# A new order of work on ScalarE, VectorE and GpSimd between the weight stages and the pairs, and in each pair of tiles

## The diff under test

It changes the order of the lists of all engines but SyncE's. In a pair, ScalarE makes the preparations of C22 and C12 and the snapshot of C11 ahead of the square of the next tile b; the other two preparations follow the square. GpSimd issues its load of the next tile b after all four `sum_3` of a pair, not after two. Ahead of the pairs: GpSimd masks the pieces 0 and 3 of W and VectorE the other six (before: 0 to 3 and 4 to 7); the loads of x tiles 4 and 5 come after all the loads of W; the row sums of tile 5 have bank 5 (before: 6) and wait for the final of F1, not F2; two small products stand inside other products than before; and VectorE's list is in another order.

```diff
--- before.py
+++ after.py
@@ -23,6 +23,8 @@
 NQ = 8
 NSTD = 6
 NP = (RC - NSTD) // 2
+POOL_MASKS = (0, 3)
+VECTOR_MASKS = (1, 2, 4, 5, 6, 7)
 BL = 2048
 
 
@@ -236,8 +238,8 @@
         small_no = {n: k for k, n in enumerate(small_list)}
 
 
-        sum_list = ["q0", "x0", "x1", "q1", "x2", "q2", "x3", "q3", "q4", "x4", "q5"]
-        sum_list += [("S1", 0), "x5", "q7", ("S4", 0), "q6"]
+        sum_list = ["q0", "x0", "x1", "q1", "x2", "x3", "q2", "q3", "q4", "x4", "x5", "q5"]
+        sum_list += [("S1", 0), "q7", ("S4", 0), "q6"]
         for p in range(1, NP):
             sum_list += [("S1", p), f"q{tile_b(p)}", ("S4", p), f"q{tile_a(p)}"]
         sum_no = {n: k + 1 for k, n in enumerate(sum_list)}
@@ -334,7 +336,7 @@
         out_no = {u: k + 1 for k, u in enumerate(out_list)}
 
         def xs_bank(i):
-            return ps[(6, 6, 6, 6, 3, 6)[i]]
+            return ps[(6, 6, 6, 6, 3, 5)[i]]
 
         def tensor_program(t):
             def y_product(i):
@@ -352,6 +354,10 @@
                                  start=(c == 0), stop=(c == SC - 1))
                     if i == 2 and c == 18:
                         group_product(0)
+                    elif i == 4 and c == 8:
+                        w_total()
+                    elif i == 5 and c == 8:
+                        group_product(2)
                 m.then_inc(prod, 1)
 
             def x_sums(i):
@@ -365,7 +371,7 @@
                 if i == 4:
                     t.wait_ge(fin, fin_no["Y", 3])
                 elif i == 5:
-                    t.wait_ge(fin, fin_no["F", 2])
+                    t.wait_ge(fin, fin_no["F", 1])
                 for h in range(8):
                     at = 32 * (h % 4)
                     m = t.matmul(xs_bank(i)[at:at + 32, :], oneb[:, 0:32],
@@ -381,8 +387,6 @@
                 for c in range(SC):
                     m = t.matmul(bank(("F", i))[:, :], xchunk(i, c), WmT32[:, c, :],
                                  start=(c == 0), stop=(c == SC - 1))
-                    if i == 4 and c == 24:
-                        group_product(2)
                 m.then_inc(prod, 1)
 
             def small_free(name):
@@ -480,7 +484,7 @@
                 if p == 0:
                     t.wait_ge(fin, fin_no["F", 4])
                 elif p == 1:
-                    t.wait_ge(fin, fin_no["F", 1])
+                    t.wait_ge(s_sum, sum_no["x5"])
                 else:
                     t.wait_ge(fin, fin_no["C12", p - 2])
                 t.wait_ge(s_op, 3 * p + 1)
@@ -549,10 +553,10 @@
             y_product(3)
             for c in range(SC):
                 if c % 4 == 0:
-                    if c < 16:
-                        t.wait_ge(w_mask, c // 4 + 1)
+                    if c // 4 in POOL_MASKS:
+                        t.wait_ge(w_mask, POOL_MASKS.index(c // 4) + 1)
                     else:
-                        t.wait_ge(w_mask_v, c // 4 - 3)
+                        t.wait_ge(w_mask_v, VECTOR_MASKS.index(c // 4) + 1)
                 for i in range(4):
                     if c == 0:
                         if i == 2:
@@ -568,7 +572,6 @@
             w_sums()
             x_sums(4)
             y_product(4)
-            w_total()
             x_sums(5)
             f_product(4)
             y_product(5)
@@ -613,8 +616,8 @@
             def w_combine(k):
                 m = AW4[:, 1, :, :]
                 if k == 0:
-                    v.wait_ge(w_mask, 4)
-                    v.wait_ge(w_mask_v, 4)
+                    v.wait_ge(w_mask, 2)
+                    v.wait_ge(w_mask_v, 6)
                     v.tensor_tensor(T1[:, 1, :, :], m[:, 0:HC, HS:TS], m[:, 0:HC, 0:HS],
                                     ALU.subtract).then_inc(tw_op, 1)
                 elif k == 1:
@@ -742,10 +745,12 @@
             square_stat(1)
             std_x_stat(2)
             group_chain(0)
+            std_x_stat(3)
             final(("Y", 0))
+            final(("Y", 1))
             square_stat(2)
-            final(("Y", 1))
-            std_x_stat(3)
+            w_mask_piece(1)
+            w_mask_piece(2)
             square_stat(3)
             w_mask_piece(4)
             group_chain(1)
@@ -754,19 +759,19 @@
             final(("Y", 3))
             w_mask_piece(6)
             w_mask_piece(7)
+            w_combine(0)
             square_stat(4)
-            w_combine(0)
+            w_combine(1)
             final(("F", 0))
             final(("F", 1))
             std_x_stat(4)
-            final(("F", 2))
-            final(("F", 3))
-            w_combine(1)
             w_combine(2)
+            std_x_stat(5)
             square_stat(5)
             sum_1(0)
             pair_x_stat(0, "S1")
-            std_x_stat(5)
+            final(("F", 2))
+            final(("F", 3))
             group_chain(2)
             square_stat(tile_b(0))
             sum_2(0)
@@ -776,13 +781,14 @@
             final(("F", 4))
             square_stat(tile_a(0))
             final(("Y", 5))
-            combine_3(0)
-            final(("F", 5))
-            combine_3(1)
             for p in range(NP):
                 if p > 0:
                     final(("C11", p - 1))
                 group_chain(group_of(p))
+                if p == 0:
+                    combine_3(0)
+                    combine_3(1)
+                    final(("F", 5))
                 if p + 1 < NP:
                     sum_1(p + 1)
                     pair_x_stat(p + 1, "S1")
@@ -886,11 +892,11 @@
             gelu(("Y", 0))
             gelu(("Y", 1))
             square(3)
-            square(4)
             prepare(("Y", 2))
             prepare(("Y", 3))
             gelu(("Y", 2))
             gelu(("Y", 3))
+            square(4)
             column_sums_w()
             column_sums_w_total()
             prepare(("F", 0))
@@ -909,11 +915,13 @@
             for p in range(NP):
                 if p > 0:
                     gelu(("C11", p - 1))
+                prepare(("C22", p))
+                prepare(("C12", p))
+                snapshot(("C11", p))
                 if p + 1 < NP:
                     square(tile_b(p + 1))
-                snapshot(("C11", p))
-                for k in ("C22", "C12", "C11", "C21"):
-                    prepare((k, p))
+                prepare(("C11", p))
+                prepare(("C21", p))
                 if p > 0:
                     gelu(("C21", p - 1))
                 snapshot(("C12", p))
@@ -974,8 +982,10 @@
                 g_.tensor_tensor(st(g, 4), st(g, 2), stt[:, 32:34], ALU.pow).then_inc(rs_set, 1)
 
             def mask_load(q):
-                if q >= 6:
-                    g_.wait_ge(w_mask, q - 5)
+                if q == 6:
+                    g_.wait_ge(w_mask, 1)
+                elif q == 7:
+                    g_.wait_ge(w_mask_v, 1)
                 g_.dma_start(out=fms(q), in_=fm_in[q, :, :]).then_inc(fm_ld[q], 16)
 
             def w_load(q):
@@ -1034,25 +1044,19 @@
                 w1_load(n)
             for i in range(4):
                 x_load(i)
-            for q in range(4):
+            for q in range(6):
                 mask_load(q)
                 w_load(q)
-            x_load(4)
-            mask_load(4)
-            w_load(4)
-            mask_load(5)
-            w_load(5)
+            w_load(6)
+            w_load(7)
             root(0)
+            add_prep(("Y", 0))
+            add_prep(("Y", 1))
             mask(0)
             mask_load(6)
-            w_load(6)
-            add_prep(("Y", 0))
-            mask(1)
             mask_load(7)
-            w_load(7)
+            x_load(4)
             x_load(5)
-            add_prep(("Y", 1))
-            mask(2)
             mask(3)
             root(1)
             add_prep(("Y", 2))
@@ -1074,9 +1078,11 @@
             x_load(tile_b(1))
             add_gelu(("F", 4))
             x_load(tile_a(1))
+            root(group_of(0))
             add_gelu(("F", 5))
             for p in range(NP):
-                root(group_of(p))
+                if p > 0:
+                    root(group_of(p))
                 if p > 0:
                     add_gelu(("C11", p - 1))
                 add_prep(("C22", p))
@@ -1086,16 +1092,17 @@
                 add_prep(("C21", p))
                 if p > 0:
                     add_gelu(("C21", p - 1))
-                add_snap(("C12", p))
                 if p + 1 < NP:
                     sum_3(p + 1, 0)
                     sum_3(p + 1, 1)
+                add_snap(("C12", p))
+                if p + 1 < NP:
+                    sum_3(p + 1, 2)
                 add_snap(("C22", p))
+                if p + 1 < NP:
+                    sum_3(p + 1, 3)
                 if p + 2 < NP:
                     x_load(tile_b(p + 2))
-                if p + 1 < NP:
-                    sum_3(p + 1, 2)
-                    sum_3(p + 1, 3)
                 add_gelu(("C22", p))
                 if p + 2 < NP:
                     x_load(tile_a(p + 2))
```

## The computation

```python
def _layernorm(x, axis=-1, eps=1e-5):
    m = jnp.mean(x, axis=axis, keepdims=True)
    v = jnp.var(x, axis=axis, keepdims=True)
    return (x - m) / jnp.sqrt(v + eps)

def _L0_attn_ref(x, w1, w2, b2, sparse_mask):
    attn = jnp.einsum('ds,td->st', w1, w2) * sparse_mask
    y = jnp.einsum('bds,st->bdt', x, attn) + b2
    return jax.nn.gelu(y, approximate=False)

def _L0_ffn_ref(x, W, mask):
    sparse_W = W * mask.astype(W.dtype)
    return jnp.einsum('bsh,oh->bso', x, sparse_W)

x = L0_attn_x                      # (2, 4096, 4096) float32
xn = _layernorm(x, axis=-1)
x = x + _L0_attn_ref(xn, w1, w2, b2, sparse_mask) + _L0_ffn_ref(xn, W, mask)
```

## Where the time went without the edit

| | us |
|---|---|
| time, median of 3 runs | 1224.71 |
| the profiled execution's own time | 1224.9 |
| its span (slowest core, core 6) | 1223.1 |
| TensorE busy in the span | 1074.3 |
| VectorE busy | 746.8 |
| GpSimd busy | 668.3 |
| ScalarE busy | 424.5 |
| a snapshot (L855), mean of 87 | 0.677 |
| TensorE waits for snapshots (L855), 27 times | 67.3 in all |
| x load, median from issue to landing | 9.7 |

### Its profile

The page is one execution under the profiler, slowest core; times in us unless marked ns, Lnnn a source line. Parts: engine busy times, 40 slices in busy tenths (PEclk is TensorE's granted clock), DMA queues, the critical chain, the costliest instruction groups (busy, mean ns, idle before and its releaser), DMA issues.

```text
span 1223.1 us, 16225 instructions; the slowest of 8 cores (1207.0 to 1223.1 us)
## 1 busy us (share of the span) xinstructions
PE 1074.3 (88%) x5228; PEld 525.5 (43%) x5228; DVE 746.8 (61%) x560; ACT 424.5 (35%) x434; POOL 668.3 (55%) x658
## 2 busy tenths in 40 slices
PE   3779999998756798999989999989899899999997
PEld 1324444443322354544444444445454444444443
DVE  0003112234437987877778888877777888887771
ACT  0000000013322354444455554444445555544441
POOL 2111111133524676776666777777676677777763
PEclk9899999999786898999999999999899999999999
DMA  7999999999942555566667665566566655656641
GB/s 105 195 173 200 188 188 183 190 177 239 211 87 87 120 113 122 120 136 141 132 136 152 126 129 134 122 132 138 130 133 142 142 121 125 139 125 132 144 114 35
DMA packets 84035, 173.03 MB, mean 141 GB/s; under 512 B 8560, under 2 KB 56176, under 8 KB 81264
## 3 DMA queue, kind: packets, MB, share of 16 engines
q0 software_dynamic: 27408, 113.26, 52.0%
q1 hardware_dynamic: 56544, 58.74, 17.0%
HBM read 262.14 MB, written 16.78 MB: 228 GB/s over the span
## 4 chain that ended last, share of the span: by engine, by line
PE 35%; DMA 29%; POOL 14%; issue 14%; ACT 3%; DVE 2%; SPq 0%; POOLq 0%; ACTq 0%; DVEq 0%
PE ps L443 18%; DMA M<-x_in 15%; PE ps L530 11%; DMA M<-w_in 6%; POOL tr L1007 4%; POOL M L1026 3%; DMA out_t<-tr 3%; DMA AW<-W_in 3%; POOL tr L997 3%; ACT sn L855 2%; PE ps L562 2%; DMA tr<-xres_in 2%; POOL tr L1016 2%; PE ps L515 1%; PE ps L351 1%
## 5 line engine op out<-in xcount | busy, mean ns | idle before, releaser
L443 PE MATMUL ps<-AW,M 128*128 128x512 bf16 x1856 | 410.8, 379 | 0.0
L443 PE MATMUL ps<-TT,M 128*128 128x512 bf16 x1392 | 329.3, 396 | 67.5 <-ACT sn L855 67.3
L650 DVE TENSOR_REDUCE S<-M 128x128 f32<-128x4096 f32 x64 | 282.3, 4411 | 17.3 <-ACT M L823 13.6
L997 POOL TENSOR_TENSOR tr<-tr,pr 128x512 f32<-128x512 f32 x128 | 179.3, 1420 | 204.1 <-ACT pr L844 184.2
L443 PEld LDWEIGHTS ps<-AW,M 128*128 128x128 bf16 x1856 | 207.8, 113 | 185.9
L813 ACT ACTIVATE M<-M 128x4096 f32<-128x4096 bf16 x36 | 130.4, 3623 | 385.3 <-PE ps L530 249.6
L443 PEld LDWEIGHTS ps<-TT,M 128*128 128x128 bf16 x1392 | 158.7, 116 | 233.0 <-issue 105.8
L530 PE MATMUL ps<-M 128*128 128x512 bf16 x832 | 182.2, 382 | 5.9 <-DMA M<-w_in 5.9
L725 DVE SCALAR_TENSOR_TENSOR tr<-ps,stt,tr 128x512 f32<-128x512 f32 x128 | 93.1, 746 | 114.3 <-PE ps L443 72.9
L586 DVE TENSOR_TENSOR AW<-ps,tr 128x512 bf16<-128x512 f32 x32 | 20.0, 684 | 205.8 <-PE ps L530 202.8
L861 ACT ACTIVATE tr<-tr 128x256 f32<-128x256 f32 (+1 forms) x122 | 51.8, 424 | 260.2 <-DVE tr L725 260.2
(11 more groups left out here) (63 smaller groups left out, 553.7 us busy)
## 6 DMA issues: line engine op xcount, KB each, us to landing
M<-x_in POOLq DMA_DIRECT2D x63, 1024.0 KB, 9.7
M<-w_in POOLq DMA_DIRECT2D x72, 512.0 KB, 22.2
tr<-b_in SPq DMA_DIRECT2D x116, 128.0 KB, 3.3
tr<-xres_in SPq DMA_DIRECT2D x116, 128.0 KB, 3.6
out_t<-tr SPq DMA_DIRECT2D x116, 128.0 KB, 3.4
tr<-sm_in SPq DMA_DIRECT2D x16, 512.0 KB, 13.3
TT<-fm_in POOLq DMA_DIRECT2D x8, 512.0 KB, 42.0
AW<-W_in POOLq DMA_DIRECT2D x8, 512.0 KB, 44.5
```

Of the source, the lines that this page charges most:

```text
L443: m = t.matmul(out[:, :], bchunk(blk, c), rhs(b_name, c), start=(first and c == 0), stop=(last and c == HC - 1), skip_group_check=True)
L650: v.tensor_reduce(S4v[:, i // 2 % 2, i % 2, :], xsq.rearrange("p (h k l) -> p k h l", h=8, l=4), AX.XY, ALU.add).then_inc(s_sum, 1)
L997: g_.tensor_tensor(slot(u), slot(u), prep_buf(n), ALU.add).then_inc(pre_op, 1)
```

## Expected

The prediction took TensorE's three waits before the pairs and, in the pairs, a loop through the loads of x as bounds: 1224.7 - 28 (seam) - 25 (28 pairs) = 1172 us, range 1146 to 1200 us.

## Timing with the edit

Slower: a run takes 0.98% more time than it did.

The kernel after the change took 1237.0 us (median of four executions), the one before 1225.6 us beside it. The ratio is 1.0098, with a 95% interval of 1.0075 to 1.0121: the change made the kernel about 1% slower, where 1172 us were forecast. The medians are over all executions and the ratios over the fast ones alone, because in some executions a part of the cores runs at a lower granted clock and takes longer.

A forecast was written before the change was run, and what follows sets the result against it.

The forecast's parts named there:

- 28 us gained ahead of the pairs: At the seam between weight stages and pairs: 28 us of TensorE's 35 us of waits gained, as VectorE's list is long there.
- three idle stretches of TensorE: Between weight stages and pairs: TensorE idle 11.83 us for column sums, 11.69 for a final, 11.48 for a statistic.
- The bound of the pairs: In the pairs: a loop through the loads of x, not TensorE, sets the time, with landings 27.6 us apart.
- 0.9 us less in each pair: On the loop through the x loads: each pair 0.9 us shorter, 25 us over 28 pairs.
- The 3.2 us taken off: In the pairs: a snapshot (0.7 us) and two GpSimd additions (2.5 us) leave the way from load landing to issue.
- TensorE's wait for the snapshot: In the pairs: this wait goes as the snapshot no longer follows the square, but lies inside the loop's slack.
- The way to the other side: In the pairs: early additions free nothing, two subtractions cost 64 us against 28 at the seam: 1261 us; slower by over 2%: 0.05.

## Looking back

### Why the prediction was wrong

The main cause of the slower kernel is GpSimd's new order in the pairs, which puts all four subtractions ahead of the load of the next tile b. With that order alone undone the kernel took 1190.4 us instead of 1237.0. The change ahead of the pairs alone gave 1200.9 us, against 1222.5 us for the kernel before beside it, and ScalarE's new order gained another 10.5 us on top of that. (The 1237.0 us were measured where the kernel before took 1225.6 us, so differences against them are uncertain by some 3 us.)

- **28 us gained ahead of the pairs, out of three idle stretches of TensorE of 35 us: right in size.** The first pair's group product, the small product that each pair has once, came 27.2 us earlier (382.37 against 409.55 us). Of the three stretches 2.5 us were left and a new one of 8.8 us stood at pair 0, which comes to 23.7 us. Most of the rest is in matmuls that ran slower behind the long idle stretches: the 32 of the product behind the second one took 11.1 us before (7.96 and 3.17) and 8.43 us after. The forecast had no term for that, so the closeness of 27.2 to 28 is in part luck. At the end, the change ahead of the pairs alone was worth 21.6 us.
- **The bound of the pairs is a turn through the loads of x (tile b lands, ScalarE squares, GpSimd works through its list, the next load of tile b goes out): right for the kernel before.** Two landings of tile b were 27.6 us apart there, and its mean pair takes 27.77 us. With GpSimd's order new in the pairs and ScalarE's as before, the pair took 29.92 us against 27.95 with both as before: 1.97 us more, near the 2.3 us of the two subtractions put into that turn.
- **0.9 us less in each pair: wrong, and this is the step that failed.** It measured 1.39 us more, 39 us over 28 pairs in place of minus 25. The step took off 0.7 us for a snapshot and 2.5 us for two of GpSimd's additions, both moved ahead of ScalarE's square and so off the way from the landing of tile b to the next load, and put on 2.3 us for the two subtractions. The subtractions cost about that. The 3.2 us taken off are the term that failed: ScalarE's new order, which was to bring them, shortened the pair by 0.41 us with GpSimd's order as before (27.95 to 27.54) and by 0.76 us with the new one (29.92 to 29.16). The two additions do run earlier, but GpSimd then stands idle for 7 us (7.48 and 7.20 in two turns) for the residual's load into the slot (the output buffer) that its next addition needs, the one for the output C11. That addition starts 6.8 us after the landing of tile b, where GpSimd's list had started 5.0 us after it before; the two subtractions come on top.
- **What stood in its place: a second turn, that the forecast had not looked for.** Output store, residual load into the same slot, GpSimd's addition, its list, x load, and the store again behind the x load. Store and residual load take 13.8 us of the 28.6 us of one such turn. GpSimd issues the load of tile b 13.4 us after the addition for C11 in it; with GpSimd's order alone put back it was 11.2 us, and the mean pair fell from 29.16 to 27.54. Before, this turn was not last: GpSimd waited 19.6 us in the whole span for residual loads, after the change 229.0. Two kernels show that it sets the time: two subtractions moved into the idle time brought 35.3 us (1201.7 us), with work and traffic unchanged, and with the bias and residual loads left out the kernel took 1181.7 us, though part of that may be the 28.3 MB less that it moved.
- **TensorE's wait for the snapshot (the copy of a partial product out of PSUM) goes: wrong, with no weight in the sum.** The waits grew from 67.3 to 105.1 us in all. The first snapshot of a pair is early now, but a later one stands behind a square that waits for VectorE.
- **The way to the other side was nearly the true one.** It said that the early additions free nothing, because GpSimd waits for later results anyway, and that the subtractions cost 2.3 us a pair, 1261 us. The cost was 46.6 to 53.2 us rather than 64, and ScalarE's new order, held to be worth nothing there, gave back 17.1 us. What GpSimd came to wait for, the slot's store and residual load, it did not name. Its 1261 us had the chance of 0.05 given to slower by over 2%; the 1% measured fell under within 2%, at 0.13.

How the small transfers are held up is settled less far. A first theory, that two x loads issued 1.3 us apart are the trouble, fell: with the load of tile a issued 7.4 us behind that of tile b the kernel took 1287.1 us, and the residual's load, which then went out behind that of tile a, took 8.4 us in one turn in place of 4.3. No run changed the size of the x loads, so how the delay goes with their size is open.

### What to carry to other kernels

Moving work earlier in an in-order engine's list may gain nothing. Follow the inputs of the entries that move up, and of the one behind them, back to their source before counting a gain: ask of each what it waits for, down to the buffer that must be stored and loaded again. Where transfers sit in the turn that sets the time, put the issue of the large load as early in the list as its buffers allow, and place work that has its inputs into the idle time that a slot's store and load leave. When a change has several parts, a square of runs (each part alone and both) tells in a few executions which one pays for which.

### What the runs showed of the hardware

A store of 128 KB issued just behind an x load of 1 MB landed only after it, so the landing of the load put a floor under the store's time. Output stores took from 1.7 us up to 10.3 us in the pairs of the kernel after. These are medians for the store of C22 over the 24 to 26 turns of each kernel between 440 and 1190 us (the load's landing is taken from the start of ScalarE's square, the store's from the next load into its slot):

| kernel | store behind the load of tile b, us | store takes, us | store lands after the load, us |
|---|---|---|---|
| before | 3.8 | 6.1 | 0.9 |
| GpSimd's order put back | 3.8 | 7.5 | 2.0 |
| after | 1.6 | 8.4 | 0.3 |
| load of tile a issued later | 1.6 | 7.7 | 0.1 |

In none of these turns did the store land more than 0.3 us ahead of the load. In the last kernel, where no second x load had gone out ahead of the store, the distance was 0.09 to 0.13 us in 21 of 24 turns, while the load itself took 8.7 to 10.4 us. A store that only shared the DMA engines with the load would hardly keep so fixed a distance, but that is an argument and not an experiment. The Trainium skill, on the page "DMA: Bandwidth & Descriptors", section "Queues, rings and completion order", says that a DMA's completion increment lands only after every earlier write from the same DMA engine, across its queues. The landings are in line with that.

TensorE's granted clock was higher in the kernel after although it stood idle for more of the time. The first row is the stretch from 450 to 1150 us of the kernel before, the second the same of the kernel after (length, busy time and instructions of PE, PEld, DVE, ACT and POOL, then the granted clock, the DMA share and GB/s):

```profile
450.00:1150.00 700.00, 643.09 (x3222) 327.52 (x3221) 557.35 (x379) 337.74 (x356) 495.07 (x453) 0.97 0.62 133
```
```profile
450.00:1150.00 700.00, 608.89 (x3076) 306.71 (x3075) 536.59 (x361) 316.52 (x337) 473.26 (x432) 1.00 0.57 127
```

In the kernel before the idle time came in one piece a pair. The timeline there has two such pieces, one of 3.60 us, after which 32 matmuls took 8.76 us, and one of 1.01 us, after which they took 7.07:

```profile
809.10 8.76 PE L443 MATMUL ps<-TT,M 128*128 128x512 bf16 x32 [3.60 <-ACT sn L855]
...
836.68 7.07 PE L443 MATMUL ps<-TT,M 128*128 128x512 bf16 x32 [1.01 <-ACT sn L855]
```

Between 450 and 1150 us the kernel after has 65 waits for snapshots, 88.2 us in all and none over 3.1 us, where the kernel before had 25, 56.9 us in all and the longest 5.1. So the kernel after had more idle time in smaller pieces, and its clock stayed at the upper level of 2.4 GHz. That the size of the pieces is the reason is not shown. The kernel with the load of tile a issued later had 65 waits too, none over 2.9 us but 119.5 us in all, and its clock was 0.98 in this stretch. In the two kernels with ScalarE's order of before and the new work ahead of the pairs it was 0.96, in the kernel with only GpSimd's order put back 0.99.
